# A gated two-layer attention and feed-forward kernel: last group in halves, unit sum shared between two engines, dispatch spread by DMA, new orders

## The edit

- The last group's second layers, from the mixing on, run in two halves of two batch elements, each with uses of the PSUM banks of its own. Its four softmax tiles have four buffers instead of two.
- The orders are split in head_steps, loop_steps, boundary_steps (between the first and the second group), end_steps and tail_steps. The down-projection of the first feed-forward, the third norm's statistics, the keys of the second attention and its first values are made in the group itself, at its end, instead of at the start of the next pass. Some copies of q and k change their engine.
- The sum of the units: in the first group all eight tiles on TensorE, by matmuls with a matrix that holds the weights; in the others four tiles on VectorE and four on TensorE.
- The dispatch weights: in the first three groups turned, stored to DRAM and loaded back with a broadcast over 64 partitions, eight loads a group; in the last group matmuls on TensorE, half as wide.
- In the last group matmuls on the identity, whose results nothing reads, stand ahead of three waits of TensorE: ten, three and three of them, by keep_busy.
- TensorE waits for the high part alone before the first matmuls of two products.

```diff
+        hid2 = [kT[:, :, :].rearrange("p a n -> p (a n)")[:, i * TOK:(i + 1) * TOK] for i in range(UNITS - 1)] + [hid2_more[:]]
+        hid2_first = [hid[:, 3 + i, :] for i in range(UNITS - 1)] + [hid2_more[:]]
...
+        disp_rows = nc.dram_tensor("disp_rows", [E, TOK], F32).ap()
+        probs_flat = probs_all[:, :, :, :].rearrange("p c i n -> p (c i n)")
+        def spread_disp(i):
+            return qT[:, 2 + i, :] if i < PAIRS - 2 else probs_flat[:, (i - PAIRS + 2) * TOK:(i - PAIRS + 3) * TOK]
...
+        for h, banks in enumerate([[4, 4, 4, 4, 4, 4, 4], [5, 6, 5, 7, 6, 6, 6]]):
+            for name, bk in zip(["mix_n", "mix_t", "o1", ("xT", 2), "lgT", "lg", "dT"], banks):
+                tail_use((name, h), bk)
+            for i in range(EB + 2 * SB):
+                tail_use((TAIL_UP4[i], h), [0, 1, 2][i % 3])
+            for i in range(EB):
+                tail_use((("bc", i), h), [4, 3][i % 2])
+        for h in range(2):
+            tail_use(("down4", h), [5, 7][h])
...
+        p1_tail = [p1, p1_more] + [kT[:, :, :].rearrange("p a n -> p (a n)")[:, i * 2 * KBLK * S:(i + 1) * 2 * KBLK * S].rearrange("p (h n) -> p h n", h=2) for i in range(2)]
...
+        def boundary_steps():
+            yield from [("f_wo", 0, 0), ("n_affine",), ("f_norm", 2), ("f_wo", 0, 1), ("n_split", 0), ("f_norm", 3)]
+            yield from [("f_wo", 1, 0), ("f_wo", 1, 1), ("f_wo", 2, 0), ("f_wo", 2, 1), ("n_split", 1), ("n_q", 0)]
+            yield from [("f_wo", 3, 0), ("f_wo", 3, 1), ("n_qc", 0), ("f_x1",), ("a_q", 1), ("f_ln2_stats",), ("a_q", 2), ("f_late", 1), ("a_q", 4)]
+            yield from [("f_late", 2), ("a_q", 5), ("a_q", 6), ("f_ln2",), ("a_k", 0), ("f_turn2",), ("a_k", 1), ("f_s2",), ("f_xbias",), ("a_xb",), ("m_load",)]
+            yield from [("f_up2", i) for i in range(UNITS)]
+            yield from [("a_k", 2), ("f_late", 3), ("e_k1",), ("f_g2", 0), ("a_k", 4), ("f_g2", 1), ("a_k", 5), ("f_g2", 2), ("f_g2", 3)]
+            yield from [("e_v1", 0), ("f_down2",), ("e_v1", 1), ("f_ln3_stats",), ("e_vd", 0), ("a_q", 3), ("a_k", 6), ("e_vd", 1), ("a_q", 7), ("b_v1", 2), ("b_vd", 2), ("a_k", 3)]
+            yield from [("b_kmask",), ("b_xbias",), ("f_ln3",)]
+            yield from [("b_turn3",), ("a_k", 7), ("a_scores", 0), ("a_exp", 0, 0), ("a_exp", 0, 1), ("b_q1",), ("a_exp", 0, 2), ("a_exp", 0, 3)]
+            yield from [("a_v", 0), ("a_vc", 0), ("a_clamp", 0), ("b_scores", 0), ("b_v1", 3), ("b_shift", 0), ("a_den", 0)]
+            yield from [("b_exp", 0), ("a_rden", 0), ("a_av", 0), ("b_vd", 3), ("a_v", 1), ("b_probs", 0), ("b_sums", 0)]
+            yield from [("a_vc", 1), ("b_scores", 1), ("b_shift", 1), ("a_c3t",), ("b_mix", 0), ("a_c3",), ("a_c3s",), ("a_gather",), ("m_norm_stats",), ("b_exp", 1)]
 
         def end_steps():
+            yield from [("b_merge",), ("a_wo", 0, 0), ("b_merge_turn",), ("n_affine",), ("a_norm", 2), ("a_wo", 0, 1), ("b_out1",), ("b_ln4_stats",)]
+            yield from [("a_norm", 3), ("a_wo", 1, 0), ("a_wo", 1, 1), ("a_wo", 2, 0), ("a_wo", 2, 1), ("b_ln4",), ("n_split", 0)]
+            yield from [("a_wo", 3, 0), ("a_wo", 3, 1), ("b_turn4",), ("n_q", 0), ("a_x1",), ("b_xt_lo",), ("b_gate",), ("n_qc", 0), ("n_q", 1)]
+            yield from [("a_ln2_stats",), ("b_gate_turn",), ("n_qc", 1)]
             for i, name in enumerate(up4_order):
+                yield ("b_dT",) if name == "dT" else ("b_up4", name[1])
+                if i == 0:
+                    yield from [("a_ln2",), ("b_gate_pick",), ("a_xbias",)]
+                if i == 4:
+                    yield ("a_turn2",)
+                if i == 7:
+                    yield from [("a_s2",), ("a_up2", 0), ("a_up2", 1)]
+                if i == 9:
+                    yield from [("a_sum", 0), ("a_sum", 1)]
+            yield from [("a_up2", i) for i in range(2, UNITS)]
+            yield from [("a_sum", 2), ("a_sum", 3), ("b_bc", 0), ("b_bc", 1), ("b_down4", EB), ("b_down4", EB + 1)]
+            yield from [("e_k1",), ("e_v1", 0), ("e_vd", 0), ("n_q", 2), ("n_qc", 2), ("b_down4", 0), ("b_bc", 2), ("a_g2", 2), ("a_g2", 3)]
+            yield from [("b_down4", 1), ("a_g2_sum",), ("b_bc", 3), ("b_bc", 4), ("a_down2",), ("a_ln3_stats",), ("b_down4", 2), ("b_down4", 3)]
+            yield from [("b_bc", 5), ("b_bc", 6), ("b_bc", 7), ("a_ln3",), ("n_split", 1)]
+            yield from [("b_down4", i) for i in range(4, EB)]
+            yield from [("b_out",), ("a_table",)]
+        def early_q(t):
+            return ((0, 1), (0,))[t] if t < 2 else (0, 1, 2)
+        def q_on_dve(t):
+            return (5,) if t == 1 else (3, 5, 7)
+        def k_on_dve(t):
+            return (0, 1, 2, 4, 5) if t == 1 else (5, 7)
+        def tail_steps():
+            yield from [("b_turn3",), ("b_kmask",), ("b_xbias",), ("b_v1", 1), ("b_vd", 1), ("b_q1",),
+                        ("b_v1", 2), ("b_vd", 2), ("b_v1", 3), ("b_vd", 3)]
+            yield from [("b_scores", 0), ("b_max", 0), ("b_shift", 0), ("b_exp", 0), ("b_scores", 1), ("b_max", 1), ("b_shift", 1)]
+            yield from [("b_scores", 2), ("b_probs", 0), ("b_exp", 1), ("b_max", 2), ("b_shift", 2), ("b_scores", 3), ("b_mix", 0)]
+            yield from [("b_probs", 1), ("b_exp", 2), ("b_sums", 0), ("b_sums", 1), ("b_max", 3), ("b_mix", 1), ("b_merge", 0), ("b_merge_turn", 0)]
+            yield from [("b_probs", 2), ("b_shift", 3), ("b_out1", 0), ("b_exp", 3), ("b_mix", 2), ("b_ln4_stats", 0)]
+            yield from [("b_probs", 3), ("b_sums", 2), ("b_ln4", 0), ("b_turn4", 0), ("b_xt_lo", 0), ("b_gate", 0), ("b_sums", 3), ("b_mix", 3)]
+            yield from [("b_up4", 0, 0), ("b_merge", 1), ("b_gate_turn", 0), ("b_up4", 1, 0), ("b_merge_turn", 1), ("b_up4", 2, 0), ("b_up4", 3, 0)]
+            yield from [("b_gate_share", 0), ("b_out1", 1), ("b_up4", 4, 0), ("b_ln4_stats", 1), ("b_up4", 5, 0), ("b_up4", EB, 0), ("b_gate_pick", 0)]
+            yield from [("b_ln4", 1), ("b_up4", EB + 1, 0), ("b_up4", EB + 2, 0), ("b_up4", EB + 3, 0), ("b_up4", EB - 2, 0), ("b_up4", EB - 1, 0)]
+            yield from [("b_turn4", 1), ("b_dT", 0), ("b_xt_lo", 1), ("b_gate", 1), ("b_down4", EB, 0), ("b_down4", EB + 1, 0), ("b_gate_turn", 1)]
+            ups = iter([name[1] for name in TAIL_UP4])
+            yield from [("b_up4", next(ups), 1), ("b_bc", 0, 0), ("b_bc", 1, 0)]
+            for i in range(EB):
+                yield from [("b_down4", i, 0), *[("b_bc", i + 2, 0)][:EB - 2 - i], ("b_up4", next(ups), 1)]
                 if i == 2:
+                    yield from [("b_gate_share", 1), ("b_gate_pick", 1)]
+                if i == 5:
+                    yield ("b_dT", 1)
+            yield ("b_out", 0)
+            yield from [("b_up4", i, 1) for i in ups]
+            yield from [("b_bc", 0, 1), ("b_down4", EB, 1), ("b_bc", 1, 1), ("b_down4", EB + 1, 1)]
             for i in range(EB):
+                yield from [("b_down4", i, 1), *[("b_bc", i + 2, 1)][:EB - 2 - i]]
+            yield ("b_out", 1)
...
+            def b_dT(t, h=None):
+                if h is not None:
+                    return
+                wait_moved(sp, "dT", t)
+                for c in range(EB // 2):
+                    wait(sp, f"disp{c}_loaded", t, 0)
+                sp.dma_start(disp_rows, dT[:]).then_inc(sems["disp_stored"], 16)
+                wait(sp, "disp_stored", t, 16)
+                rows = disp_rows.rearrange("(i s) n -> s i n", s=2)
+                for c in range(EB // 2):
+                    for s in range(2):
+                        half = slice(64 * s, 64 * s + 64)
+                        if c < EB // 2 - 1:
+                            dst = qT[half, 2 + 2 * c:4 + 2 * c, :]
+                        else:
+                            dst = probs_flat[half, 0:2 * TOK].rearrange("p (i n) -> p i n", i=2)
+                        sp.dma_start(dst, rows[s, 2 * c:2 * c + 2].partition_broadcast(64)).then_inc(sems[f"disp{c}_loaded"], 16)
...
+            def a_sum(t, i):
+                wait(dve, "hid_ready", t, i + 1)
+                if i == 0:
+                    dve.tensor_scalar(g2[:], hid2[0], fcol[:, 2, 0:1], b2col[:, 0:1], ALU.mult, ALU.add).then_inc(sems["half_sum"], 1)
                 else:
-                    wait_moved(dve, "s2", t)
-                if i == 0:
-                    dve.tensor_scalar(g2[:], hid2[0], fcol[:, 2, 0:1], b2col[:, 0:1], ALU.mult, ALU.add).then_inc(sems["g2_step"], 1)
-                else:
-                    wait(dve, "g2_step", t, i)
+                    wait(dve, "half_sum", t - 1, i)
                     dve.scalar_tensor_tensor(out=g2[:], in0=hid2[i], scalar=fcol[:, 2, i:i + 1], in1=g2[:], op0=ALU.mult, op1=ALU.add)\
-                        .then_inc(sems["g2_step"], 1)
+                        .then_inc(sems["half_sum"], 1)
+            def a_g2_sum(t):
+                wait_full(dve, "g2", t)
+                wait(dve, "half_sum", t - 1, UNITS // 2)
```

(152 more changed lines are left out.)

595 lines of the change are left out of this document (327 added, 268 removed).

## The computation

```python
# x: 16 x 128 x 128; ctx: 16 x 120 x 128
x = x + tanh(g_xattn[0]) * L0_xattn(layernorm(x), ctx)  # 16 heads of 64, clipped softmax
x = x + tanh(g_ffn[0])   * L0_ffn(layernorm(x))
x = x + tanh(g_xattn[1]) * L1_xattn(layernorm(x), ctx)  # 16 heads of 8, keys taken in strides 1, 2, 4, 8
x = x + tanh(g_ffn[1])   * L1_ffn(layernorm(x))
# L0_ffn: 64 units of 16 inner ones
s = einsum('btd,dm->btm', x, Win) + bin_
h = relu(s[..., None] * W1 + b1)
g = einsum('btmh,mh->btm', h, W2) + b2
out = einsum('btm,md->btd', g, Wout) + bout
# L1_ffn: top 2 of 16 experts, and a shared one
shared = (silu(x @ sfc1.T) * (x @ sfc2.T)) @ sfc3.T
dispatch = softmax of the two largest of x @ gate_w.T, zero elsewhere
h = silu(einsum('td,ehd->teh', xf, w1))
moe = einsum('teh,te,edh->td', h, dispatch, w2)
```

## The kernel as it stood

| | |
|---|---|
| time, median of 3 | 445.84 us (443.77 to 446.17) |
| the profiled execution's own time | 445.33 us |
| its span | 443.6 us |
| TensorE matmul busy | 377.4 us (85%) |
| VectorE busy | 285.9 us (64%) |
| ScalarE busy | 230.4 us (52%) |
| GpSimd busy | 81.8 us (18%) |
| mean granted TensorE clock | 0.958 |

### Its profile

One profiled execution on the slowest core, in us unless ns is written; L12 is line 12 of the kernel. 1 busy time (PEld: TensorE's weight loads), 2 busy tenths in 40 slices (PEclk: granted clock), 3 DMA queues, 4 the chain that ended last, 5 costly groups with the idle time before them and its releaser, 6 DMA issues. The chain is left out here.

```text
span 443.6 us, 8782 instructions
## 1 busy us (share of the span) xinstructions
PE 377.4 (85%) x3427; PEld 303.8 (68%) x3427; DVE 285.9 (64%) x863; ACT 230.4 (52%) x396; POOL 81.8 (18%) x144
## 2 busy tenths in 40 slices
PE   0699987879999999789999998899998974674796
PEld 0487886657879777667799677668887763543475
DVE  3726845757996567767876567657865677692433
ACT  3467635745666457546564647455662560353240
POOL 3852004140200223301002041400002222100100
PEclk9999999799999999999999999899999996898599
DMA  6831220100113000200312000001130000000000
GB/s 190 221 77 45 73 80 22 47 0 2 50 51 98 1 1 23 71 0 28 73 50 49 0 24 24 1 1 51 50 98 1 0 1 24 0 1 0 2 0 24
DMA packets 19776, 17.26 MB, mean 39 GB/s; under 512 B 5512, under 2 KB 17432, under 8 KB 19608
## 3 DMA queue, kind: packets, MB, share of 16 engines
q1 hardware_dynamic: 19736, 16.71, 13.5%
HBM read 15.53 MB, written 1.18 MB: 38 GB/s over the span
## 5 line engine op out<-in xcount | busy, mean ns | idle before, releaser
L612 POOL TENSOR_TENSOR b_rs<-b_mv,eps 128x4 f32<-128x4 f32 x12 | 5.1, 425 | 228.7 <-DVE b_mv L781 228.7
L1421 PE MATMUL ps<-down_w,hid 128*128 128x128 f32 x320 | 42.5, 282 | 0.6 <-ACT hid L1110 0.6
L1421 PEld LDWEIGHTS ps<-down_w,hid 128*128 128x128 f32 x320 | 38.1, 191 | 6.7 <-issue 4.1
L1031 ACT ACTIVATE probs<-ps 120x512 f32<-120x512 f32 x64 | 33.2, 603 | 12.3 <-PE ps L1220 12.3
L1037 ACT COPY qT<-ps 128x512 f32<-128x512 f32 x32 | 18.8, 587 | 39.8 <-PE ps L1248 39.8
L858 DVE TENSOR_REDUCE mx<-ps 128x4 f32<-128x480 f32 (+1 forms) x64 | 20.7, 386 | 22.1 <-PE ps L1330 22.0
L956 DVE TENSOR_TENSOR hid<-ps,hid 128x512 f32<-128x512 f32 x32 | 21.6, 685 | 18.3 <-PE ps L1413 18.3
L1220 PE MATMUL ps<-qT,kT 64*120 64x128 f32 x512 | 31.9, 274 | 0.2 <-DVE kT L743 0.2
L1220 PEld LDWEIGHTS ps<-qT,kT 64*120 64x120 f32 x512 | 29.3, 180 | 3.7 <-issue 3.7
L1259 PE MATMUL ps<-wo_s,qT 128*128 128x128 f32 x256 | 30.6, 276 | 1.1 <-DVE qT L760 1.1
L1110 ACT ACTIVATE hid<-ps 128x512 f32<-128x512 f32 x40 | 23.9, 599 | 14.4 <-PE ps L1133 12.2
(11 more groups left out here) (222 smaller groups left out, 902.8 us busy)
## 6 DMA issues: line engine op xcount, KB each, us to landing
rb<-rden_rows SPq DMA_DIRECT2D x32, 256.0 KB, 3.8
c_in<-in_ctx_dram SPq DMA_DIRECT2D x8, 240.0 KB, 3.4
x_in<-in_x_dram SPq DMA_DIRECT2D x4, 256.0 KB, 2.9
kT<-in_L_xattn_Wkv_dram SPq DMA_DIRECT2D x1, 1024.0 KB, 7.1
hid<-in_L_ffn_w_dram SPq DMA_DIRECT2D x2, 512.0 KB, 5.4
out_dram<-xs SPq DMA_DIRECT2D x4, 256.0 KB, 2.4
kT<-in_L_xattn_Wq_dram SPq DMA_DIRECT2D x1, 512.0 KB, 4.8
wo_s<-in_L_xattn_Wo_dram SPq DMA_DIRECT2D x1, 512.0 KB, 7.3
```

The source lines that it names most:

```text
L1031: act.activation(probs[:, c], bank(("s", b, c))[0:S].rearrange("p (i n) -> p i n", i=4), ACT.Exp, scale=DH ** -0.5).then_inc(moved_of(("s" ...
L1421: last = pe.matmul(bank("down4")[:, b * D:(b + 1) * D], hid[:, i, b * N:(b + 1) * N], down_w[:, i, :], start=(i == EB and b == 0), stop=(i ...
```

## Measured

Faster: a run takes 8.7% less time than it did.

The kernel takes 407.3 us (median of four, 406.46 to 408.49) against 446.0 us: ratio 0.913, 95% interval 0.908 to 0.919, 38.7 us less. An execution that is over 1.5% above the fastest of its kernel counts as slow, and the ratios go by the others.

What follows compares the result with a forecast made beforehand. The prediction took TensorE to bound the kernel wherever two groups overlap, with gains only where it waits. From 445.8 us, +3 - 18 - 6 - 3 gave about 422, plus 2 for spreading: 424 us, range 411 to 438.

Steps and rivals of the forecast that it cites:

- The middle passes were taken as bound by TensorE's work: Where two groups overlap: TensorE busy 68.28 of 70 us from 110 to 180 us, so only TensorE work counts there.
- 3 us back at their boundaries: Two later boundaries between groups, 4.1 us idle from 180 to 210 us: 3 us gained in all.
- The 2 us for the spreading: Dispatch weights through DRAM: 2 us added because eight loads a group, as large as those of 3.8 us, may come late.
- More work on TensorE: +3 us: TensorE work: 24 spreading matmuls to DMA, about -8 us; unit sum at about 1.1 us a pair, +11 us; net +3.
- The first boundary: -6 us: From 50 to 110 us, 8.8 us idle at a clock of 0.94: the new order should give back 6 us.
- The last group: -18 us: From 360 to 444 us: halves and an earlier start recover half of 37 us of idle time and clock loss.
- The other side: Loads and strict order delay down-projections some 6 us in three groups, half-wide instructions eat the tail's gain: 449 us; slower 0.07.

## Afterwards

### Why the prediction was wrong

The main cause of the measured 38.7 us is that TensorE no longer waits: its idle time fell from 66.2 to 27.9 us and the loss to a lowered clock from about 14 to about 1.5 us, though its work rose by about 14 us. With the down-projection of the units, the third norm and the first keys and values put back from the end of a pass to the head of the next, and the rest kept as nearly as it goes, the kernel took 418.1 us instead of 407.3. With all unit tiles of the later groups summed on VectorE it took 412.2 and 415.0 us, and 420.7 and 422.1 us in two executions whose clock was lower; with the last group in one whole 413.0 us, with the start as before 410.4 us. The direction was forecast; a gain of 22 us was expected, and the sum went wrong in these terms.

- **The middle passes were taken as bound by TensorE's work: +3 us for the unit sum on TensorE, 3 us back at their boundaries, +2 us for the spreading through DRAM, +2 us in all. This is the step that failed.** Measured from the first to the third output: 188.6 us before, 177.1 after, -11.5 us. (The 3 us for the sum belong to the whole kernel; they are all put here.) The forecast rested on a stretch of 70 us with 68.3 us busy, and on one boundary with 4.1 us idle. The whole passes had 16.5 us of idle time and 2.5 us of clock loss, and 8.3 us of TensorE's waits in the whole kernel, in three places (the longest, 5.7 us, from the end of the third pass into the last group), were for VectorE's last sum of units; 6.8 us of them lie in these two passes, and the forecast had no term for them. After the change 4.0 us of idle time and no clock loss are left. With the pieces put back at the heads of the passes the two grew by 3.3 and 3.0 us; with the unit sums back on VectorE they grew by 2.3 and 1.2 us.
- **The 2 us for the spreading were not lost.** It takes 12.4 us in the third group from the store to the landing of the sixth of eight loads, but TensorE waits for it 1.2 us in all. Without the moved pieces under it one of these waits rises from 0.6 to 2.0 us; order and spreading belong together. The spreading was not tried by itself against matmuls on TensorE.
- **More work on TensorE: +3 us.** Sized too low, and yet harmless. The unit sum's 40 matmul instructions are 14.0 us busy, 1.4 us a pair (1.1 us and 11 us in all were forecast). The spreading fell by 5.8 us, from 11.6 to 5.8, where 8 were forecast: in the last group eight matmuls became sixteen half as wide that take nearly as long, 0.37 us against 0.38 us. And the fillers, 4.2 us, were not in the sum. But the sum on TensorE replaces a wait for VectorE: with it back on VectorE, TensorE was 6.2 us less busy and the kernel 5 us slower, in the execution that has a trace.
- **The first boundary: -6 us.** To the first output 9.2 us were gained. Some 3 us of this are the start, for which nothing was forecast: with GpSimd's setup and the split of the weights back ahead of the first norm the kernel took 410.4 us, 3.1 us more, and its first output came 2.7 us later. The other 6 us fit the forecast, though the order of the first boundary was not tried by itself. From 50 to 110 us TensorE is busy 57.0 us instead of 51.2, at full clock instead of 0.94.
- **The last group: -18 us**, half of 37 us of idle time and clock loss. Measured -16.2 us, right in size, but not by the halves alone: with the last group in one whole the kernel took 5.7 us more (10 us more idle time and clock loss, 6 us less work), and the pieces moved ahead of the last group are worth 5.2 us there. The rest, some 5 us, is left to the four softmax buffers and the order of the pieces, which were not tried alone.
- **The other side, 449 us by late loads and half-wide instructions**, did not come about: the loads were covered, and the halves gained.

The terms that missed are 13.5 us in the middle passes (-11.5 against +2) and 3.2 us at the start, less 1.8 us in the last group, where less was gained than forecast: 14.9 us between a forecast of -22 and -36.9 us in the traces (the span fell by 36.8).

### What to carry to other kernels

Where two groups are pipelined, read idle time and clock of the engine that bounds over a whole period, from one output to the next, and not over the stretch in the middle that is full: here the full stretch hid 8 us a pass. A short chain from engine to engine (down-projection, residual, norm, transpose) cost almost nothing here under a long run of independent matmuls, and that run is best taken from the same pass; the same pieces can cover a long DMA. Work moved on to the busiest engine can still pay, if it ends a wait of that engine.

### What the runs showed of the hardware

- Four norm instructions of VectorE (128 x 128, fp32, SBUF to SBUF) took 1.12 us alone and 2.87 us while GpSimd ran memsets and a selection, one memset of 1.80 us among them. The Trainium skill, in "SBUF — State Buffer", section "SBUF: two separate sides", says that VectorE's two-port forms and GpSimd share one pair of ports as an exclusive lock, so that the loser waits for a whole instruction; the trace agrees in kind: the four took 1.75 us longer, about that one memset.
- From 360 to 380 us the clock was 0.91 with the fillers and without them, at 15.9 and 14.4 us busy, but 0.77 where the last group ran in one whole and TensorE was busy 11.4 us of the 20. The clock of a stretch moves between the two levels of 1.2 and 2.4 GHz. The Trainium skill, in "TensorE: Matmul & The Clock Gate", section "Part 1: The HAM clock gate (the 'warmup' mystery)", says that low activity lowers the clock to the half and activity restores it; the windows of these runs agree.
- Eight loads of 256 KB with a broadcast over 64 partitions each, issued 0.6 us apart, took 4.9 us (median of the 18 into qT) and 6.8 us (the 6 into probs) to land, against 3.9 us for those of the same size that are issued in pairs in the same kernel.
- At the start the clock row does not show all. In the kernel after TensorE's first 512-wide products follow each other at 0.43 us, and from 19.15 us on at 0.23 us, while the windows from 10 to 26 us show a granted clock of 1.00; the kernel before has the same at its start. The table's clock loss leaves this out in both. Start us, us, instruction:

```profile
16.30 0.63 PE L1327 MATMUL ps<-lat_lo,wq_hi 128*128 128x512 f32 x1
16.73 0.63 PE L1323 MATMUL ps<-lat_hi,wq_hi 128*128 128x512 f32 x1
...
20.32 0.39 PE L1327 MATMUL ps<-lat_lo,wq_hi 128*128 128x512 f32 x1
20.55 0.40 PE L1323 MATMUL ps<-lat_hi,wq_hi 128*128 128x512 f32 x1
```
